# Decay multiplies of a decoder layer: GpSimd's share of each head group from four of ten to all ten

## Chip, core and metric

The kernel runs on one core of a Trainium2 chip. The metric is the device time of one execution in microseconds; the time before is the median of three runs. In the profile PE is TensorE's matmuls (PEld its weight loads), DVE is VectorE, ACT is ScalarE, POOL is GpSimd and SP is SyncE, which issues most DMAs.

## The reference

One decoder layer on `x` of 4 x 512 x 128 in float32: self-attention with 16 heads of 8 dimensions and a power-law decay over the distance, cross attention to 77 context rows, and a mixture of eight experts, each behind a layer norm and each added to its input. Cut to what matters here:

```python
def power_law_mask(n, decay_scale):                      # decay_scale = 0.25
    delta = (i - j).astype(jnp.float32)
    decay = jnp.where(delta > 0, -decay_scale * jnp.log(jnp.maximum(delta, 1.0)), 0.0)
    return jnp.where(j > i, -jnp.inf, decay)

scores = jnp.einsum('bhnd,bhmd->bhnm', Q, K) / jnp.sqrt(jnp.float32(dk))
scores = scores + power_law_mask(N, DECAY_SCALE)[None, None]
attn = jax.nn.softmax(scores, axis=-1)
out = jnp.einsum('bhnm,bhmd->bhnd', attn, V)

x = x + attention(layernorm(x))
x = x + cross_attention(layernorm(x), ctx, mask)
x = x + experts(layernorm(x))
```

The added decay is the logarithm of a factor, so the kernel takes the exponential of the scores first and then multiplies by `max(delta, 1) ** -0.25` (0 above the diagonal). These products are the decay multiplies.

## The kernel before

The four batches run one after the other through a software pipeline. A batch's self-attention has twelve slots of four steps each. Beside the self-attention of batch `s` run the cross attention of the batch before (`c`) and the experts of the one before that (`e`). Each engine has its own queue with this order written out by hand in a function `slot`; semaphores connect them, and an engine never passes an instruction of its queue that waits. After the last batch's twelve slots its cross attention and experts run on as a tail.

A batch's 16 heads are four groups of four (`GROUPS`), three slots each. The causal scores of a group are packed into ten tiles of 128 x 512 float32 (`PIECES`): tiles 0 to 3 in the group's first slot, one a step, 4 to 7 in the second, 8 and 9 at the start of the third (`SETS`). A tile goes through these stations:

- TensorE computes the scores into one of two PSUM banks (`s_scores`), with the row maximum already subtracted by extra rows of the stacks `Qs` and `Ks`.
- ScalarE writes the exponential to `Ps` in SBUF (`s_exp`, line 673).
- GpSimd (`decay_tiles`, line 593) or VectorE (`s_decay`, line 905) multiplies the tile in place by `dec`; both operands are in SBUF. Tiles 0, 3, 5 and 8 of each group are GpSimd's (`POOL_TILES`, line 76). VectorE's come a step after the exponential.
- TensorE multiplies a whole set by the values a slot later (`s_values`), after waits on `dec_dve` and `dec_pool`.

The maxima of the next group are made meanwhile: TensorE computes scores into two banks (`s_max`), VectorE reduces eleven tiles from PSUM (line 881), one or two a step, and TensorE waits for a bank to come free. After the eleventh, in step 1 of a group's second slot, VectorE splits the maxima into three bfloat16 parts by four short instructions, each waiting for the one before (`split`, lines 893 to 899). They are transposed on TensorE, copied by ScalarE (`mxT`), written out and read back into `Qs` by two DMAs on SP's queue, and then the next group's scores can start.

The next batch is prepared in slots 4 to 6: VectorE takes the statistics of `x` (slot 4, step 2), GpSimd computes the reciprocal root (`s_norm_step`, lines 560 and 562, behind slot 4's decays in its queue), VectorE applies it (`xn`, line 838, slot 4, step 3, behind its decays), TensorE transposes and projects, VectorE splits queries and keys into parts (lines 857 to 864), and SP writes them out and reads the stacks back.

GpSimd's queue also holds the values plus bias (`Vs`, line 580) at the start of a batch, the norm of the cross attention and of the experts (`x_norm_step`, lines 585 and 587, after the decays of slots 2 and 11) and a bias sum `xb` (line 569, end of slot 2). VectorE also splits the context's keys (lines 946 to 950, slot 0), the cross queries `qx_part` (lines 962 to 966, slot 3) and the cross maxima (lines 893 to 899, slot 6).

Of the kernel before, what the change touches and what calls it, by code (L numbers as in the profile page):

```python
# [72 lines left out]
X_VALUES = {(8, 3): 0, (9, 1): 1, (9, 3): 2, (10, 3): 3}  # L73
TPG = len(PIECES)
TILES = TPG * len(GROUPS)
POOL_TILES = (0, 3, 5, 8)


def heads(half, e):
# [8 lines left out]
def on_pool(t):  # L88
    return t % TPG in POOL_TILES

# [1439 lines left out]
```

## Time and profile before

| | us |
|---|---|
| median of three runs (595.33 to 597.8) | 596.87 |
| span of the profiled execution | 594.5 |
| VectorE busy | 373.3 |
| of it the 96 decays of line 905 | 74.4 |
| GpSimd busy | 128.9 |
| of it the 64 decays of line 593 | 83.1 |
| TensorE busy | 392.6 |

The profile is one execution. Its span runs from its first to its last instruction; the median of the runs is 2.4 us above it. Mean granted TensorE clock: 0.779 of full speed. A row of the timeline begins with the start in us from the span's start and the duration in us; "x2" means two merged in one row, and the bracket tells how long the engine was idle before and what ended that.

### The profile page before, as it was taken

What the parts mean: (1) busy time and instruction counts of PE and PEld (TensorE: products, weight loads), DVE (VectorE), ACT (ScalarE), POOL (GpSimd) and SP (SyncE); (2) the same over time, 40 slices, a digit from 0 to 9 for tenths busy, and PEclk for the clock granted to TensorE, in tenths of its full rate; (3) what the DMA queues carried; (4) which work ended last, traced back from release to release, by engine and by line L of the source; (5) the groups of instructions that cost most, each with busy time, mean ns of one, the idle gap of its engine ahead of it and who ended that gap; (6) DMA issues with size and microseconds to landing.
All of it is one profiled execution on the core that took longest, in us unless ns stands there. A gap on an engine that the chain in (4) does not pass through costs nothing. (4 is left out here: it accounts for less than half of the span.)

```text
span 594.5 us, 7783 instructions
## 1 busy us (share of the span) xinstructions
PE 392.6 (66%) x2342; PEld 192.9 (32%) x2348; DVE 373.3 (63%) x877; ACT 184.0 (31%) x341; POOL 128.9 (22%) x143
## 2 busy tenths in 40 slices
PE   0416757776666696776755887876877757646366
PEld 0212323333233333432533323432542233430134
DVE  5456877687667768595468667485786357350363
ACT  0200434343322473322312462222325612104220
POOL 3250541243321222320221222231211300000000
PEclk9955977697658699587857598578977977876889
DMA  6171002331042303100503204100500000310000
GB/s 168 65 175 33 3 21 87 70 69 34 27 100 73 86 5 70 32 3 0 142 2 100 58 3 81 20 1 1 123 4 12 2 7 12 81 44 8 0 0 19
DMA packets 24418, 27.36 MB, mean 46 GB/s; under 512 B 9888, under 2 KB 22420, under 8 KB 22932
## 3 DMA queue, kind: packets, MB, share of 16 engines
q1 hardware_dynamic: 22520, 25.78, 17.9%
q10 hardware_dynamic: 1864, 1.18, 0.7%
q8 instruction: 15, 0.25, 0.2%
q14 instruction: 19, 0.16, 0.1%
HBM read 19.34 MB, written 7.61 MB: 45 GB/s over the span
## 5 line engine op out<-in xcount | busy, mean ns | idle before, releaser
L881 DVE TENSOR_REDUCE mx<-bank 128x1 f32<-128x384 f32 (+3 forms) x176 | 107.7, 636 | 83.3 <-PE bank L1178 74.2
L593 POOL TENSOR_TENSOR Ps<-Ps,dec 128x512 f32<-128x512 f32 x64 | 83.1, 1298 | 297.4 <-ACT Ps L673 297.4
L673 ACT ACTIVATE Ps<-bank 128x512 f32<-128x512 f32 x160 | 92.7, 600 | 155.0 <-PE bank L1178 145.9
L1178 PE MATMUL bank<-Ks,Qs 96*128 96x128 bf16 (+3 forms) x256 | 83.3, 367 | 40.3 <-DMA Ks<-k_scr 19.6
L905 DVE TENSOR_TENSOR Ps<-Ps,dec 128x512 f32<-128x512 f32 x96 | 74.4, 791 | 15.1 <-ACT Ps L673 15.1
L1178 PE MATMUL bank<-Qs,Ks 99*128 99x512 bf16 (+3 forms) x256 | 71.4, 356 | 13.2 <-DMA Qs<-mx_scr 5.2
L1178 PE MATMUL bank<-diag_b,id_b 128*128 128x128 bf16 x256 | 59.2, 255 | 0.0
L1178 PE MATMUL bank<-Ps,Vs 128*32 128x256 f32 (+3 forms) x512 | 57.3, 553 | 1.0 <-DVE Ps L905 0.9
L1178 PE MATMUL bank<-xeT,wgu_sb 128*128 128x512 f32 x80 | 53.2, 795 | 5.6 <-ACT atT L641 2.1
L1178 PEld LDWEIGHTS bank<-Ks,Qs 96*128 96x128 bf16 x256 | 28.5, 111 | 81.6 <-issue 36.0
L724 ACT ACTIVATE Px<-bank 128x512 f32<-128x512 f32 x64 | 36.0, 598 | 25.4 <-PE bank L1178 25.4
L1178 PEld LDWEIGHTS bank<-Qs,Ks 99*128 99x128 bf16 x256 | 25.9, 115 | 48.3 <-issue 21.2
L973 DVE TENSOR_REDUCE mxx<-bank 128x5 f32<-128x385 f32 (+1 forms) x48 | 25.9, 576 | 18.2 <-PE bank L1178 17.7
L1178 PE MATMUL bank<-Kx,Qx 99*128 99x77 bf16 x256 | 19.7, 239 | 21.6 <-DVE mxx L973 11.9
L1178 PE MATMUL bank<-Qx,Kx 102*128 102x512 bf16 x64 | 26.1, 458 | 11.6 <-DMA Qx<-mxx_scr 7.9
L1178 PEld LDWEIGHTS bank<-diag_b,id_b 128*128 128x128 bf16 x256 | 29.3, 114 | 6.9 <-issue 3.8
L1178 PE MATMUL bank<-wd_sb,hm 128*128 128x128 f32 x160 | 22.1, 307 | 7.3 <-DVE hm L1046 7.3
L1178 PEld LDWEIGHTS bank<-xeT,wgu_sb 128*128 128x128 f32 x80 | 18.5, 250 | 23.8 <-issue 10.3
L1178 PEld LDWEIGHTS bank<-wd_sb,hm 128*128 128x128 f32 x160 | 21.4, 220 | 9.6 <-issue 6.0
L1178 PEld LDWEIGHTS bank<-Kx,Qx 99*128 99x128 bf16 x256 | 15.3, 122 | 26.6 <-DVE mxx L973 15.5
L742 ACT ACTIVATE th<-bank 128x512 f32<-128x512 f32 x20 | 11.9, 597 | 38.2 <-PE bank L1178 38.2
L1185 PE MATMUL bank<-sq_f,xn 128*128 128x128 f32 x16 | 4.4, 432 | 27.0 <-DVE xn L838 27.0
(149 smaller groups left out, 463.3 us busy)
## 6 DMA issues: line engine op xcount, KB each, us to landing
Qs<-q_scr SPq DMA_DIRECT2D x24, 192.0 KB
Ks<-k_scr SPq DMA_DIRECT2D x24, 192.0 KB
Qx<-qx_scr SPq DMA_DIRECT2D x12, 384.0 KB
q_scr<-q_part SPq DMA_DIRECT2D x4, 384.0 KB, 2.6
k_scr<-k_part SPq DMA_DIRECT2D x4, 384.0 KB, 3.3
qx_scr<-qx_part SPq DMA_DIRECT2D x4, 384.0 KB, 2.5
k_scr<-k_part SPq DMA_DIRECT2D x4, 256.0 KB, 3.5
out<-yo SPq DMA_DIRECT2D x4, 256.0 KB, 3.3
```

Of the source, the lines that this page charges most:

```text
L593: pool.tensor_tensor(Ps[:, t % TPG, :], Ps[:, t % TPG, :], dec[:, kind_of(t), :], ALU.mult).then_inc(dec_pool, 1)
L673: act.activation(Ps[:, t % TPG, :], sc_bank[t % 2][:, :], ACT.Exp, scale=SCALE)\
L724: act.activation(Px[:, t % 8, :], c_bank[u % 2][:, :], ACT.Exp, scale=SCALE)\
L742: act.activation(th[:, :], c_bank[0][:, :], ACT.Tanh, scale=0.5).then_inc(tanh_done, 1)
L881: dve.tensor_reduce(mx[:, qt, g:g + k], mx_bank[n % 2][:, 0:k * w].rearrange("p (h k) -> p h k", k=w), axis=AX_X, op=ALU.max, negate=True) ...
L905: dve.tensor_tensor(Ps[:, t % TPG, :], Ps[:, t % TPG, :], dec[:, kind_of(t), :], ALU.mult).then_inc(dec_dve, 1)
L973: dve.tensor_reduce(mxx[:, qt, h:h + k], c_bank[u % 2][:, 0:k * NK].rearrange("p (h k) -> p h k", k=NK), axis=AX_X, op=ALU.max, negate=Tru ...
L1178: return pe.matmul(dst, lhsT, rhs, start=start, stop=stop, skip_group_check=True)
L1185: last = pe.transpose(mx_bank[0][:, P * t:P * t + P], xn[:, t, :], id_f)
```

## The change

`POOL_TILES` names all ten tiles of a group. `on_pool` is then true for every tile: VectorE's queue issues no decay, GpSimd's issues ten per group in tile order, at the places in its queue where it issued four. The counts that the values wait for follow: `dec_pool` rises by 40 a batch and `dec_dve` never.

```diff
@@ -73,7 +73,7 @@
 X_VALUES = {(8, 3): 0, (9, 1): 1, (9, 3): 2, (10, 3): 3}
 TPG = len(PIECES)
 TILES = TPG * len(GROUPS)
-POOL_TILES = (0, 3, 5, 8)
+POOL_TILES = tuple(range(TPG))
```

## Rows read from the trace of the kernel before

**Rows 1.** Page, part 1: busy us (share of the span) and instructions, by engine.

```profile
PE 392.6 (66%) x2342; PEld 192.9 (32%) x2348; DVE 373.3 (63%) x877; ACT 184.0 (31%) x341; POOL 128.9 (22%) x143
```

**Rows 2.** Windows: us; busy us of PE, PEld, DVE, ACT, POOL; clock, DMA.

```profile
60.00:131.00 71.00, 51.27 (x361) 22.99 (x360) 54.72 (x108) 29.09 (x51) 24.81 (x20) 0.82 0.18 46
...
475.00:594.00 119.00, 71.67 (x341) 37.70 (x342) 52.84 (x178) 22.80 (x43) 3.68 (x7) 0.78 0.09 21
```

**Rows 3.** Timeline, first batch: start us, us, engine, line, operation.

```profile
75.44 1.28 DVE L881 TENSOR_REDUCE mx<-bank 128x1 f32<-128x512 f32 x2
...
76.19 0.39 PE L1178 MATMUL bank<-Ks,Qs 96*128 96x512 bf16 x1 [0.53 <-DVE mx L881]
...
76.64 0.68 DVE L905 TENSOR_TENSOR Ps<-Ps,dec 128x512 f32<-128x512 f32 x1
```

**Rows 4.** Page, part 5: busy us, mean ns | idle us before, releaser.

```profile
L593 POOL TENSOR_TENSOR Ps<-Ps,dec 128x512 f32<-128x512 f32 x64 | 83.1, 1298 | 297.4 <-ACT Ps L673 297.4
...
L905 DVE TENSOR_TENSOR Ps<-Ps,dec 128x512 f32<-128x512 f32 x96 | 74.4, 791 | 15.1 <-ACT Ps L673 15.1
```

**Rows 5.** Line 905 alone: ns min/median/max, and who waited (us, times).

```profile
L905 DVE TENSOR_TENSOR Ps<-Ps,dec x96: 658/683/1760, 61.7 to 474.7; 128x512 f32<-128x512 f32 x96
...
  PE bank L1178: 0.9, 2
```

**Rows 6.** Timeline of VectorE: first and last decay of the path.

```profile
61.66 0.68 DVE L905 TENSOR_TENSOR Ps<-Ps,dec 128x512 f32<-128x512 f32 x1
...
474.73 0.83 DVE L905 TENSOR_TENSOR Ps<-Ps,dec 128x512 f32<-128x512 f32 x1
```

**Rows 7.** Line 593 alone: ns min/median/max.

```profile
L593 POOL TENSOR_TENSOR Ps<-Ps,dec x64: 1256/1268/1823, 59.8 to 473.7; 128x512 f32<-128x512 f32 x64
```

**Rows 8.** Timeline, first group: first and last exponentials, values of its first set.

```profile
59.10 0.60 ACT L673 ACTIVATE Ps<-bank 128x512 f32<-128x512 f32 x1 [5.78 <-PE bank L1178]
...
65.83 1.68 ACT L673 ACTIVATE Ps<-bank 128x512 f32<-128x512 f32 x3 [0.92 <-PE bank L1178]
...
64.40 1.07 PE L1178 MATMUL bank<-Ps,Vs 128*32 128x512 f32 x8
```

**Rows 9.** Timeline of VectorE and GpSimd at two places.

```profile
66.23 2.96 DVE L905 TENSOR_TENSOR Ps<-Ps,dec 128x512 f32<-128x512 f32 x3
...
66.99 1.65 POOL L593 TENSOR_TENSOR Ps<-Ps,dec 128x512 f32<-128x512 f32 x1 [1.33 <-ACT Ps L673]
...
67.44 1.75 DVE L905 TENSOR_TENSOR Ps<-Ps,dec 128x512 f32<-128x512 f32 x1
...
68.61 1.72 POOL L569 TENSOR_TENSOR xb<-xin,brow 128x512 f32<-128x512 f32 x1
...
222.62 1.27 POOL L593 TENSOR_TENSOR Ps<-Ps,dec 128x512 f32<-128x512 f32 x1 [1.78 <-ACT Ps L673]
...
222.80 1.12 DVE L893 CAST mx_part<-mx 128x16 bf16<-128x16 f32 x1 [0.22 <-DVE mx L881]
```

**Rows 10.** Line 893 alone: ns min/median/max.

```profile
L893 DVE CAST mx_part<-mx x16: 174/316/1116, 51.2 to 453.0; 128x16 bf16<-128x16 f32 x16
```

**Rows 11.** Timeline of VectorE: the first instruction of two splits.

```profile
65.38 0.32 DVE L893 CAST mx_part<-mx 128x16 bf16<-128x16 f32 x1
...
428.51 0.68 DVE L893 CAST mx_part<-mx 128x16 bf16<-128x16 f32 x1
```

**Rows 12.** Timeline of GpSimd and VectorE, start of the second batch.

```profile
133.44 2.48 POOL L593 TENSOR_TENSOR Ps<-Ps,dec 128x512 f32<-128x512 f32 x2
...
136.66 0.22 DVE L946 TENSOR_TENSOR kx_r<-kx_f,kx_part 128x77 f32<-128x77 f32 x1
```

**Rows 13.** Timeline of GpSimd and VectorE at the first norm step in the loop.

```profile
81.38 0.55 POOL L560 TENSOR_TENSOR ve<-mv,eps_sb 128x4 f32<-128x4 f32 x1 [2.54 <-DVE mv L831]
...
83.34 1.26 POOL L593 TENSOR_TENSOR Ps<-Ps,dec 128x512 f32<-128x512 f32 x1
...
83.51 1.95 DVE L838 TENSOR_SCALAR xn<-xin,mv,rstd 128x128 f32<-128x128 f32 x4 [1.02 <-POOL rstd L562]
```


## The prediction

> **What bounds the kernel now.** I read the page's busy shares first [rows 1]. No engine is full: TensorE 66%, VectorE 63%, ScalarE 31%, GpSimd 22%. With nothing full, a microsecond taken from VectorE counts only where somebody waits for it just then. The windows by stretch come next [rows 2]: after 60 us of start-up a first batch of 71 us, then three longer ones, and from 475 us a tail without any self-attention. VectorE is busiest in the first batch, 54.7 of 71 us, and GpSimd is busy for 24.8 us there. That batch runs without another batch's cross attention beside it, so its tiles come fastest. The timeline shows the knot [rows 3]: VectorE runs two maxima, a decay, two maxima, a decay, with no idle time, and TensorE waits 0.53 us for a maximum bank before it can go on.
>
> **What comes off VectorE.** 96 decays go, 74.4 us in all [rows 4], 683 ns in the median [rows 5]. To see how much counts I followed the timeline back from the start of the tail: each instruction to what released it, or to the one before it on its engine. This path goes through 28 of the 96 decays: 6 in the first batch (3.6 us), 5 in the second (5.3), 9 in the third (6.7), 7 in the fourth (5.5) and the last one of all (0.75), from the one at 61.66 to the one at 474.73 us [rows 6]. That is 21.8 us, which includes long ones of up to 1.76 us. I take it whole: **-21.8**. It is the most that can be gained, since another path may stand close behind. The other 68 decays (about 53 us) lie beside TensorE's work.
>
> **What GpSimd gets.** 96 more decays at 1,268 ns [rows 7] are 122 us; it goes from 129 to some 250 us of 594, so the total has room. The burst does not. A head group is ten tiles, 12.7 us on GpSimd; ScalarE delivers the first group's ten exponentials between 59.10 and 67.51 us [rows 8]. GpSimd, starting at 59.8, would end the tenth at 72.5 us, and `xb` behind it at 73.8, as the next group's tiles arrive. From the first tile of a dense group to its end GpSimd has a backlog. Over the whole span its 64 decays come with 297.4 us of idle time ahead of them [rows 4], 4.6 us each, most of it after the first batch; there a backlog forms only in bursts, above all in each batch's last group.
>
> The values matmuls run a slot behind: today TensorE waits 0.9 us for a decay in all [rows 5]. In the first group the fourth tile would end at 64.9 us, half a microsecond after the values start on its set today, 64.40 [rows 8]; with two or three such sets in the first batch, and a slot of cover later, I cost that at nothing. If the cover went everywhere it would be half a microsecond for each of 48 sets, which belongs to the third rival. The wait on `dec_dve` becomes one that is met from the start: nothing. ScalarE writes a tile of `Ps` only after the values of the group before, so it meets no new wait of its own.
>
> **The price: one path for two engines.** At 222.62 us a decay runs on GpSimd [rows 9]; the cast that opens the split of the maxima is issued at 222.80 and takes 1.12 us instead of its shortest 0.174 [rows 10]. It ends with GpSimd's decay. At 66 us the two take turns [rows 9]: VectorE runs three decays, GpSimd's tile comes at 66.99 and takes 1.65 us for want of the path, VectorE's third then takes 1.75, and the `xb` queued on GpSimd 1.72 after it. So whoever waits goes next, and an instruction queued behind does not pass it. Maxima, which read PSUM, take 1.28 us for two [rows 3], beside a decay as alone.
>
> The Trainium skill (SBUF — State Buffer, Summary: rules for kernel authors) says that when VectorE and GpSimd contend in this way the second to issue fully blocks until the first finishes, and to schedule whichever is off the critical path. The trace agrees with the blocking (1.12 us for 0.174). By that advice the change is wrong, since the long holder then stands against short VectorE steps that are on the path; with the blocking the sum comes out as below, without it as in the first rival.
>
> *Splits.* Each group's maxima are split by four short dependent instructions (lines 893 to 899) in step 1 of a slot, when the group's first decays are queued. Then comes a transpose, a copy and two DMAs before the next group's scores. Against a backlog the first waits half a decay (0.63 us) and each of the three others up to one more (1.26), as GpSimd takes the path in between. Six of the sixteen fall on a backlog, the first at 65.38 us and the last at 428.51 [rows 11]: three in the first batch and one in each later one. Bounds per split: 0.28 us (twice what the first one waits today, its median of 316 less 174 ns) and 0.63 + 3 x 1.26 = 4.4. I take two turns of the three, 3.1, less what these six wait today (0.14 to 0.94 us, mean 0.5): **+15.6**; bounds 0 and +23.4.
>
> *Keys of the context.* After the value rows `Vs`, four tiles are due together in batches two to four; today two remain, at 133.44 us [rows 12]. Lines 946 to 950, then free at 0.2 us each, meet the backlog. Bounds 0 and 3 x 1.26 = 3.8 a batch; I take 1.5: **+4.5**.
>
> *Other instructions that read only SBUF on the path*: `xn` (four instructions, today held from 83.51 to 85.46 by one decay, with two behind the norm later [rows 13]), `qx_part`, the split of the cross maxima, `qk_r`. Eleven places at 0 to 1.27 us; I take 0.55 each, **+6**, bounds 0 and +14.
>
> **The norm step.** `s_norm_step` stands in GpSimd's queue behind slot 4's tiles. Today only tile 5 is among them and the queue waits 2.54 us for the statistics [rows 13]. Afterwards tiles 4 to 7 are ahead. In the first batch, with the exponentials as they come, the fourth ends at 84.0 us instead of a norm start at 81.38: 2.6 us, for which VectorE's `xn` and behind it TensorE's transposes wait, and then the next batch's projections. In the other batches the tiles come early enough (under 0.9 us late, and covered by a wait for the query stack). **+2.6**; bounds 0 and 5. In slots 2 and 11, `x_norm_step` comes a tile later: a microsecond where mean and variance are late anyway or `xn2` still waits for a maximum; nothing, 1 us each if that cover goes.
>
> **Sum.** -21.8 + 15.6 + 4.5 + 6 + 2.6 = +6.9 us on the span of 594.5, so 601.4. The median of the runs is 596.9, 2.4 above the span, which I add: 603.8, about 604. With all prices at their lower bounds it would be 575; with all at the upper (23.4 + 11.4 + 14 + 5 - 21.8 = +32), 629.
>
> **The rivals.** About 0.5% (3 us) is what a measurement of this kernel can tell from no change.
>
> *Fewer turns, and a faster kernel.* If GpSimd has drained when the splits begin, as it has where exponentials lie far apart, the price is some 6 us of waits plus 2.6 for the norm: -13, or 584. Its place is the six splits. It decides when the port waits on the path fall below 21.8 - 2.6 = 19.2 us, about fifteen decays of 1.27; my sum has 26. For it speaks that GpSimd is idle most of the span and that more than half of the price rests on a backlog worked out from today's spacing; against it that VectorE's relief brings the exponentials closer together. Chance 0.22.
>
> *Even.* Port waits at 62 to 85% of mine, 594 to 600: the relief is paid back in port waits. Chance 0.18.
>
> *GpSimd sets the pace.* VectorE's short steps wait for the whole backlog, three to five decays, or each set's values wait for it too. Then the six splits cost 3.9 to 5.5 us each, 23 to 33 in place of 15.6: 612 to 621. The turns at 66 us speak against it. Chance 0.12.
>
> My own case, slower by a per cent or so (600 to 612), has 0.48. So faster 0.22, same 0.18, slower 0.60. The range from 590 to 617 leaves out some half of the faster rival's room and the slower end of the last one's.
>
> **What the profile afterwards would show.** VectorE's busy time falls by less than 74 us, to between 305 and 320, because its short instructions grow; GpSimd's rises to about 250. The casts of line 893 and the three behind it should have means near 1 us instead of 0.2 to 0.46, most in the first batch. GpSimd's decays stay at 1.27 us, with runs of four and more without idle time. The norm at the end of slot 4 of the first batch starts 2 to 5 us later against its group. The tail from its start on keeps its 119 us within one. The prediction is wrong if the splits stay below 1 us each: then the path lost its 22 us for nothing. It is wrong the other way if maxima from PSUM slow down, or TensorE's values begin to wait for GpSimd in every group.

## The result, and the profile after

The changed kernel takes **620.12 us** (median of four runs, 619.35 to 623.75) against 597.18 for the kernel before, timed beside it: the medians are 22.9 us apart, and the ratio of the runs is 1.042 (95% interval 1.037 to 1.047). Medians here are over all executions of a kernel, ratios leave out the few slow ones. Slower was forecast, but 604 us, in a range that ended at 617. The profiled execution spans 621.9 us, 27.4 more than before.

The page of the changed kernel, part 1 (busy us, share of the span, instructions), and the group of GpSimd's decays from its part 5:

```profile
PE 397.7 (64%) x2348; PEld 197.0 (32%) x2348; DVE 357.3 (57%) x781; ACT 185.6 (30%) x341; POOL 242.5 (39%) x239
...
L593 POOL TENSOR_TENSOR Ps<-Ps,dec 128x512 f32<-128x512 f32 x160 | 200.9, 1280 | 219.2 <-ACT Ps L673 218.8
```

GpSimd did what was forecast: 160 decays at a mean of 1,280 ns, where 64 had 1,298 [rows 4]. VectorE did not. It lost 96 decays, 74.4 us, and its busy time fell only from 373.3 [rows 1] to 357.3. The window of the changed kernel's first batch (us; busy us of PE, PEld, DVE, ACT, POOL; clock, DMA) says it again: 71 us long with 54.72 us of VectorE and 24.81 of GpSimd before [rows 2], it is now 79 us long with nearly as much VectorE and twice the GpSimd.

```profile
60.00:139.00 79.00, 51.84 (x344) 23.37 (x343) 52.47 (x80) 28.53 (x50) 52.33 (x43) 0.79 0.14 38
```

So VectorE's other instructions have grown. The groups by line, with shapes kept apart, show which. Of the changed kernel, the split of the maxima first, then four of the other groups that grew (busy us, mean ns | idle us before):

```profile
L893 DVE CAST mx_part<-mx 128x16 bf16<-128x16 f32 x16 | 7.6, 477 | 2.0 <-DVE mx L881 1.7
L895 DVE TENSOR_TENSOR mx_r<-mx,mx_part 128x16 f32<-128x16 f32 x16 | 17.8, 1111 | 0.5
L897 DVE CAST mx_part<-mx_r 128x16 bf16<-128x16 f32 x16 | 13.9, 871 | 0.5
L899 DVE TENSOR_TENSOR mx_part<-mx_r,mx_part 128x16 bf16<-128x16 f32 x16 | 12.8, 803 | 0.6
...
L838 DVE TENSOR_SCALAR xn<-xin,mv,rstd 128x128 f32<-128x128 f32 x16 | 14.8, 1298 | 6.0 <-POOL rstd L562 6.0
...
L962 DVE TENSOR_TENSOR qx_r<-qx_f,qx_part 128x512 f32<-128x512 f32 x4 | 4.8, 1202 | 2.6 <-ACT qx_part L705 2.6
...
L895 DVE TENSOR_TENSOR mxx_r<-mxx,mxx_part 128x64 f32<-128x64 f32 x4 | 3.9, 984 | 0.1
...
L950 DVE TENSOR_TENSOR kx_part<-kx_r,kx_part 128x77 bf16<-128x77 f32 x4 | 1.9, 488 | 0.1
```

The same split groups of the kernel before:

```profile
L893 DVE CAST mx_part<-mx 128x16 bf16<-128x16 f32 x16 | 7.3, 456 | 2.0 <-DVE mx L881 1.7
L895 DVE TENSOR_TENSOR mx_r<-mx,mx_part 128x16 f32<-128x16 f32 x16 | 4.8, 301 | 0.5
...
L899 DVE TENSOR_TENSOR mx_part<-mx_r,mx_part 128x16 bf16<-128x16 f32 x16 | 2.8, 175 | 0.5
L897 DVE CAST mx_part<-mx_r 128x16 bf16<-128x16 f32 x16 | 2.8, 174 | 0.6
```

Together 17.7 us have become 52.1, and it is the second to the fourth instruction that grew, not the first. The waits on it, in the list of waits (us in total, times, longest), of the kernel before and then of the changed one:

```profile
PE bank L1220 <- DVE mx_part L899: 7.9, 6, 2.7
```

```profile
PE bank L1220 <- DVE mx_part L899: 28.7, 13, 4.4
```

The other groups grew far less: the context's keys by 2.3 us, `xn` by 2.9, `qx_part` by 3.0, the split of the cross maxima by 3.3, the cast of the queries by 1.1, in all 12.6; what else grew comes to 2.7. These sums do not add up to the engine's busy time, in which records that overlap count once: all groups together are 397.7 us before and 373.1 after, against 373.3 and 357.3 busy.

How a split meets GpSimd's queue can be read in the second slot of one group of the third batch, which GpSimd enters from a long idle time. Timeline of the changed kernel (start us, us):

```profile
313.26 0.60 ACT L673 ACTIVATE Ps<-bank 128x512 f32<-128x512 f32 x1 [8.97 <-PE bank L1178]
...
313.93 4.97 POOL L593 TENSOR_TENSOR Ps<-Ps,dec 128x512 f32<-128x512 f32 x4 [7.46 <-ACT Ps L673]
314.15 1.08 ACT L673 ACTIVATE Ps<-bank 128x512 f32<-128x512 f32 x2 [0.29 <-issue]
...
315.16 0.17 DVE L893 CAST mx_part<-mx 128x16 bf16<-128x16 f32 x1 [0.22 <-DVE mx L881]
...
315.37 1.12 DVE L895 TENSOR_TENSOR mx_r<-mx,mx_part 128x16 f32<-128x16 f32 x1
315.66 1.68 ACT L673 ACTIVATE Ps<-bank 128x512 f32<-128x512 f32 x3 [0.43 <-PE bank L1178]
...
316.52 1.19 DVE L897 CAST mx_part<-mx_r 128x16 bf16<-128x16 f32 x1
317.74 1.19 DVE L899 TENSOR_TENSOR mx_part<-mx_r,mx_part 128x16 bf16<-128x16 f32 x1
...
318.99 0.40 PE L1220 MATMUL bank<-id_b,mx_part 128*128 128x128 bf16 x4 [2.28 <-DVE mx_part L899]
```

And the same group in the kernel before:

```profile
292.92 0.60 ACT L673 ACTIVATE Ps<-bank 128x512 f32<-128x512 f32 x1 [8.85 <-PE bank L1178]
...
293.80 1.08 ACT L673 ACTIVATE Ps<-bank 128x512 f32<-128x512 f32 x2 [0.29 <-issue]
...
294.48 1.27 POOL L593 TENSOR_TENSOR Ps<-Ps,dec 128x512 f32<-128x512 f32 x1 [8.51 <-ACT Ps L673]
...
295.32 1.68 ACT L673 ACTIVATE Ps<-bank 128x512 f32<-128x512 f32 x3 [0.43 <-PE bank L1178]
...
298.25 0.17 DVE L893 CAST mx_part<-mx 128x16 bf16<-128x16 f32 x1 [0.22 <-DVE mx L881]
...
298.87 0.18 DVE L899 TENSOR_TENSOR mx_part<-mx_r,mx_part 128x16 bf16<-128x16 f32 x1
```

GpSimd had been idle for 7.46 us, and in the kernel before for 8.51; the exponentials come in the same rhythm in both, six within 4.1 us. Four decays then queue for 5 us, and the split comes in the middle of them. The cast slips in where one decay ends and the next begins; each of the three instructions behind it, which needs the one before, finds the next decay running and waits it out: 1.12, 1.19, 1.19 us for work of 0.17. Of the sixteen splits the first, at 51 us, comes ahead of all decays. The other fifteen, each from the start of its first instruction to the end of its fourth, take 18.5 us in all in the kernel before (0.8 to 1.8 each) and 53.0 in the changed one (2.2 to 4.9 each). Of their 45 instructions behind a first one, 36 take 1.12 to 1.19 us, where the kernel before has two.

So close a sequence of exponentials is no condition. One group of the fourth batch is among the sparsest, with 18.8 us from the exponential of its tile 4 to the end of that of its tile 9. GpSimd comes to tile 5 from 6.13 us of idle time there and has only two decays together, tiles 5 and 6, and the split still takes 2.18 us, against 1.17 in the kernel before. Timeline of the changed kernel:

```profile
408.72 2.50 POOL L593 TENSOR_TENSOR Ps<-Ps,dec 128x512 f32<-128x512 f32 x2 [6.13 <-ACT Ps L673]
...
409.48 0.54 DVE L893 CAST mx_part<-mx 128x16 bf16<-128x16 f32 x1 [0.21 <-DVE mx L881]
410.06 1.19 DVE L895 TENSOR_TENSOR mx_r<-mx,mx_part 128x16 f32<-128x16 f32 x1
411.28 0.17 DVE L897 CAST mx_part<-mx_r 128x16 bf16<-128x16 f32 x1
```

### The profile page after: what moved, and what is told of

The parts are those of the page before. It is cut to its first block and busy times, and to the rows that moved or that the text cites. A ratio compares the mean times of both kernels' runs of the same rounds, so it can differ in the third digit from the quotient of the medians.

```text
span 621.9 us, 7765 instructions
## 1 busy us (share of the span) xinstructions
PE 397.7 (64%) x2348; PEld 197.0 (32%) x2348; DVE 357.3 (57%) x781; ACT 185.6 (30%) x341; POOL 242.5 (39%) x239
## 5 line engine op out<-in xcount | busy, mean ns | idle before, releaser
L593 POOL TENSOR_TENSOR Ps<-Ps,dec 128x512 f32<-128x512 f32 x160 | 200.9, 1280 | 219.2 <-ACT Ps L673 218.8
L881 DVE TENSOR_REDUCE mx<-bank 128x1 f32<-128x384 f32 (+3 forms) x176 | 109.0, 639 | 113.7 <-PE bank L1178 108.1
L1178 PE MATMUL bank<-Ks,Qs 96*128 96x128 bf16 (+3 forms) x256 | 85.9, 378 | 44.9 <-DVE mx L881 24.7
L1178 PE MATMUL bank<-Qs,Ks 99*128 99x512 bf16 (+3 forms) x256 | 73.2, 364 | 10.3 <-ACT Ps L673 3.6
L1178 PE MATMUL bank<-diag_b,id_b 128*128 128x128 bf16 x256 | 61.4, 263 | 0.0
L1178 PE MATMUL bank<-xeT,wgu_sb 128*128 128x512 f32 x80 | 50.2, 757 | 3.5 <-ACT atT L641 2.1
L724 ACT ACTIVATE Px<-bank 128x512 f32<-128x512 f32 x64 | 36.1, 598 | 27.4 <-PE bank L1178 27.3
L973 DVE TENSOR_REDUCE mxx<-bank 128x5 f32<-128x385 f32 (+1 forms) x48 | 26.1, 578 | 20.9 <-PE bank L1178 20.3
L585 POOL TENSOR_TENSOR vex<-mvx,eps_sb 128x4 f32<-128x4 f32 x8 | 1.6, 204 | 90.8 <-DVE mvx L831 90.8
L1178 PE MATMUL bank<-Kx,Qx 99*128 99x77 bf16 x256 | 20.8, 247 | 20.6 <-DVE mxx L973 10.1
L1178 PE MATMUL bank<-Qx,Kx 102*128 102x512 bf16 x64 | 26.1, 464 | 11.7 <-DMA Qx<-mxx_scr 8.9
L913 DVE RECIPROCAL denx<-bank 128x32 f32<-128x32 f32 x8 | 2.9, 356 | 43.8 <-PE bank L1349 42.2
L1220 PE MATMUL bank<-id_b,mx_part 128*128 128x128 bf16 x64 | 7.6, 253 | 28.7 <-DVE mx_part L899 28.7
L641 ACT ACTIVATE mxT<-bank 12x512 bf16<-12x512 bf16 x16 | 9.3, 584 | 51.8 <-PE bank L1220 51.8
```

The source lines that it names most:

```text
L585: pool.tensor_tensor(vex[:, :], mvx[:, :, 1], eps_sb[:, :], ALU.add).then_inc(x_rstd, 1)
L593: pool.tensor_tensor(Ps[:, t % TPG, :], Ps[:, t % TPG, :], dec[:, kind_of(t), :], ALU.mult).then_inc(dec_pool, 1)
L641: act.activation(dst, src, ACT.Copy).then_inc(signal, 1)
L724: act.activation(Px[:, t % 8, :], c_bank[u % 2][:, :], ACT.Exp, scale=SCALE)\
L881: dve.tensor_reduce(mx[:, qt, g:g + k], mx_bank[n % 2][:, 0:k * w].rearrange("p (h k) -> p h k", k=w), axis=AX_X, op=ALU.max, negate=True) ...
L913: dve.reciprocal(d[:, :, :], v[:, :, 16:32:8]).then_inc(steps, 1)
```

## Experiments

Two theories stood at the start. A: the price is paid at the path that VectorE shares with GpSimd, above all in the splits. B: GpSimd as a queue sets the pace (values, norm), or the relief was never there. In the later runs the two letters stand for the two readings that the run is to tell apart, as its expectation says. Ratios are against the kernel before, timed on the same chip (median 597.67 for runs 1, 2, 3 and 6, 596.72 for 4, 5, 7 and 8, 596.29 for the last four).

**1. The relief alone.** The kernel before, with VectorE's decays cut to one column of 512, so their scaling is left out; GpSimd keeps its four tiles.

```diff
-dve.tensor_tensor(Ps[:, t % TPG, :], Ps[:, t % TPG, :], dec[:, kind_of(t), :],
+dve.tensor_tensor(Ps[:, t % TPG, 0:1], Ps[:, t % TPG, 0:1], dec[:, kind_of(t), 0:1],
```

> The kernel before, with VectorE's six decays of a group cut to one column each and GpSimd's four left whole (so most of the decay is left out): the relief without the port's price. Theory A (the path loses its 22 us of decays and the changed kernel pays them back, and 23 more, in port waits): 575 to 582 us. Theory B (another path stands close behind, the relief is worth little and the price is little more than the measured 23 us): 590 to 597.

580.09 us, ratio 0.970 (0.963 to 0.976): **-17.6 us**, as A had it. The relief is real. It is not the whole relief, since the 96 cut decays still take their place on VectorE:

```profile
L905 DVE TENSOR_TENSOR Ps<-Ps,dec 128x1 f32<-128x1 f32 x96 | 22.0, 242 | 18.7 <-ACT Ps L673 18.5
```

The run takes 52.4 of their 74.4 us away. If the 28 on the path have this mean of 242 ns, 6.8 us of its 21.8 remain and 15.0 go (an estimate); the kernel gained 17.6. So the run does not show that 21.8 was too much.

**2. The port alone.** The kernel before, whole, plus what GpSimd would get: six multiplies a group into a tile that nobody reads.

```diff
...
+                    else:
+                        pool.wait_ge(idle_done, START + DVE_N * b + applied_before(t, False) - 1)
+                        pool.tensor_tensor(idle_t[:, :], dec[:, kind_of(t), :], dec[:, kind_of(t), :],
+                                           ALU.mult).then_inc(idle_done, 1)
```

> The kernel before, with all its decays where they were, and GpSimd running six more multiplies of the same size per group into an idle tile, in the order of the tiles: the port's price without the relief, and no decay on GpSimd that a values matmul waits for except the four. Theory A (port): as after plus the relief lost, 630 to 645 us, with splits of 3 to 4 us. Theory B (GpSimd's decays come too late for the values and the norm step): 600 to 612, since the values still get six of ten tiles from VectorE.

635.42 us, ratio 1.068 (1.058 to 1.077): **+37.8 us** from work whose result nobody waits for, in A's range. GpSimd's own decays and norm steps stand behind it in the queue, but no values matmul waits for GpSimd, and `xn` waits 4.4 us for the reciprocal root as before. Three of its split groups:

```profile
L901 DVE TENSOR_TENSOR mx_r<-mx,mx_part 128x16 f32<-128x16 f32 x16 | 12.3, 767 | 0.6
L899 DVE CAST mx_part<-mx 128x16 bf16<-128x16 f32 x16 | 12.0, 748 | 2.0 <-DVE mx L887 1.7
...
L905 DVE TENSOR_TENSOR mx_part<-mx_r,mx_part 128x16 bf16<-128x16 f32 x16 | 9.7, 609 | 0.6
```

The two halves, -17.6 and +37.8, make +20.2, near the measured 22.9. That is a rough check only, and in part luck: the fifteen splits take 39.2 us here, where the changed kernel has 53.0, and VectorE's own decays, which the changed kernel does not have, grow by 9.7 us.

**3. The split first.** The changed kernel, with GpSimd held before tiles 4 to 7 until the group's split is done.

```diff
...
+                if s % 3 == 1 and max_stage(s, last):
+                    n, grp = max_group(b, s)
+                    pool.wait_ge(mx_split, START + 16 * n + 4 * grp + 4)
```

> The changed kernel, with GpSimd waiting for a group's split before it starts on the second set (tiles 4 to 7): the four short instructions meet an idle port, but the decays come later than in the changed kernel. Theory A (port at the splits): 590 to 598 us, splits near 1 us each. Theory B (late decays, GpSimd's queue sets the pace): 622 to 632, slower than the changed kernel.

618.82 us, ratio 1.033 (1.026 to 1.041): the gain did not come, though the splits are clean at 0.8 us each. The list of waits shows what took its place:

```profile
POOL Ps L596 <- DVE mx_part L902: 79.9, 13, 10.1
...
DVE xn L841 <- POOL rstd L562: 15.0, 4, 4.8
PE bank L1181 <- POOL Ps L596: 11.4, 10, 2.4
```

GpSimd stood still for 79.9 us, up to 10.1 at once, and TensorE's values and the norm now waited for it. Both theories' ranges missed. Holding the long engine back cost as much as the clean splits gained; the run alone could not tell A from B.

**4. The second set on VectorE.** GpSimd takes tiles 0 to 3, 8 and 9; the tiles that queue when the split runs are VectorE's.

```diff
-POOL_TILES = (0, 3, 5, 8)
+POOL_TILES = (0, 1, 2, 3, 8, 9)
```

> Tiles 0 to 3, 8 and 9 on GpSimd, tiles 4 to 7 on VectorE: six decays of a group on GpSimd, none of them queued while the maxima are split. Theory A (what counts is whether a decay runs on GpSimd while the four split instructions run): splits near 1 us each, sum 13 to 17 us, and 585 to 595 us, below the kernel before. Theory B (what counts is how many decays GpSimd has): half way between before and after, 604 to 612.

599.96 us, ratio 1.003 (0.998 to 1.007). The splits are clean (12.1 us for the fifteen) and VectorE has 32 decays fewer, and still nothing is gained. It lies between the two theories' ranges, so the length of the split alone does not set the time.

**5. The first set on GpSimd.** As 4, with tiles 0 to 3 only (`POOL_TILES = (0, 1, 2, 3)`).

> Four tiles of a group on GpSimd as in the kernel before, but tiles 0 to 3 instead of 0, 3, 5 and 8. Theory A (port at the splits, and the decays of tiles 1 and 2 between VectorE's maxima are 13 of the 28 on the path): splits near 0.9 us, 582 to 592 us. Theory B (the number of tiles counts, not which): 594 to 600, as before.

595.81 us, ratio 0.999 (0.994 to 1.004): no change, as B had it, although the splits, 13.1 us, are 5.4 shorter than before. Run 10 comes back to this.

**6. The split away from the shared path.** The changed kernel, with the four instructions of the split written as reductions over one element, which have one input. The remainders are copied instead of subtracted, so the maxima are kept to bfloat16 only.

```diff
-                    split(mx, mx_r, mx_part, mx_split, 16 * b + 4 * grp)
+                    split_by_reduce(mx, mx_r, mx_part, mx_split, 16 * b + 4 * grp)
...
+                return dve.tensor_reduce(dst, one(x), axis=AX_X, op=ALU.max)
```

> The changed kernel, with the four instructions of each self-attention split replaced by reductions over a dimension of one, which have one input and no two-port form (the remainders are not subtracted, so the subtracted maxima are wrong by a rounding): everything on GpSimd stays. Theory A (port at the splits): 586 to 596 us, split near 0.9 us. Theory B (late decays): 615 to 622, unchanged.

592.05 us, ratio 0.995 (0.990 to 0.999): **-28.1 us** against the changed kernel, from 64 short instructions. A's range held it. GpSimd's queue is as it was, so this is the run that decides for A; what it leaves out of the computation is put back in run 8. The fifteen splits take 12.0 us.

**7. The norm ahead.** The changed kernel, with the norm's GpSimd step issued ahead of the decays of tiles 4 to 7.

```diff
-                    decay_tiles(s, i)
                     if i == 4 and not last:
                         s_norm_step(s + 1)
+                    decay_tiles(s, i)
```

> The changed kernel with the norm step of the next batch moved in GpSimd's queue ahead of slot 4's four decays instead of behind them: the norm's term of the sum alone. Theory A (2.6 us, in the first batch, as the prediction has it; two more decays of tiles 8 and 9 then meet the four instructions of xn less): 614 to 619 us. Theory B (the norm step waits behind the decays in every batch and is a main cause): 600 to 612. If GpSimd, waiting for the statistics, delays the second set instead: 622 to 628.

621.47 us, ratio 1.039 (1.033 to 1.045): no gain over the change as it was, short of even A's small one. The norm step does start earlier, in the first batch 7.6 us behind its group's first exponential instead of 12.2, but `xn` then runs among the decays and takes 20.5 us in all instead of 14.8. The norm's place in the queue is no main cause.

**8. The exact split away from the path.** All three parts exact, by six reductions: beside each value stands its negated part, and a sum over the pair gives the remainder.

```diff
...
+                        (pa[0], one(mx[:, :, :, 0]), ALU.max, False),
+                        (mx[:, :, :, 1], one(pa[0]), ALU.max, True),
+                        (mx_r[:, :, :, 0], mx[:, :, :, :], ALU.add, False),
+                        (pa[1], one(mx_r[:, :, :, 0]), ALU.max, False),
+                        (mx_r[:, :, :, 1], one(pa[1]), ALU.max, True),
+                        (pa[2], mx_r[:, :, :, :], ALU.add, False))):
```

> The changed kernel with the whole three-part split done by six reductions that have one input (copies over a dimension of one, remainders as a sum over a pair of value and negated part), all ten decays on GpSimd. Theory A: six short instructions of 0.2 us instead of four, so 0.4 us more per group than the run with four reductions (592), 592 to 600 us. Theory B (that run was fast because its maxima lacked the remainders): 612 to 622.

595.44 us, ratio 0.999 (0.995 to 1.003): **-24.7 us** against the changed kernel, as A had it. Run 7, whose splits take 48.5 us and whose times were taken in the same set as these, is 26.0 us slower. Two of the six groups, and TensorE's wait for the split:

```profile
L906 DVE TENSOR_REDUCE mx_r<-mx 128x16 f32<-128x32 f32 x16 | 3.0, 186 | 0.6
...
L906 DVE TENSOR_REDUCE mx_part<-mx 128x16 bf16<-128x16 f32 x16 | 2.7, 170 | 2.0 <-DVE mx L881 1.8
```

```profile
PE bank L1237 <- DVE mx_part L906: 9.1, 6, 5.0
```

Each split takes 1.22 us, all fifteen 18.4: the length of the kernel before, with none of the waits on GpSimd. TensorE waits 9.1 us for it, where the changed kernel has 28.7 and the kernel before 7.9. The Trainium skill (SBUF — State Buffer, Who interferes with whom) says that on trn2 a `tensor_reduce` never contends with GpSimd, and that a cast can, and an operation with both inputs in SBUF does where GpSimd reads SBUF. The trace agrees: 170 ns as a reduction, up to 1,206 ns as a cast of the same data.

**9 to 12. Combinations** with this exact split: the kernel before (9), tiles 0 to 3 on GpSimd (10), all ten tiles and the norm ahead (11), tiles 0 to 5 and 9 on GpSimd (12, `POOL_TILES = (0, 1, 2, 3, 4, 5, 9)`).

> The kernel before with the exact split written as one-input reductions. The fifteen splits inside the loop took 18.5 us there in the kernel before and about 15 us would be left with no meeting on the port at all, so both theories expect 591 to 598 us; a time below 590 would mean that the port cost the kernel before more than its splits show.

596.51 us, ratio 1.000 (0.996 to 1.003). As expected: its fifteen splits keep their length, 18.4 us for 18.5, so there was nothing to win. It is the control for run 8: the new form of the split is worth nothing by itself.

> GpSimd takes tiles 0 to 3, VectorE six tiles, and the split is made of one-input reductions. Theory A (the splits are nearly all of the loss, the decays' place of computing otherwise matters little): 590 to 596 us, no better than the kernel before by more than its splits give. Theory B (taking the early tiles from VectorE is a gain that the splits hid): below 588 us.

603.84 us, ratio 1.015 (1.009 to 1.021): both theories missed. It is run 5 with another split, and there the new form makes the split longer: 18.4 us for fifteen instead of 13.1. These 5.3 us are nearly all of the 5.5 by which the span is longer; outside the split VectorE's groups agree with run 5's to about 1 us each. That the longer split is the cause is not shown by a run of its own. Run 9 has splits of the same length and is 7.3 us faster, so the first four tiles seem to be a worse choice for GpSimd than 0, 3, 5 and 8, which run 5's shorter splits hid. Why they are worse stays open.

> All ten decays on GpSimd, the exact split as one-input reductions, and the norm's GpSimd step issued ahead of the decays of tiles 4 to 7. Theory A (what is left of the loss, 12.5 us, is partly the normalisation that waits for its reciprocal root, 9.6 us of waits in the run with the rounded split): 585 to 591 us. Theory B (the rest lies in the other instructions that meet GpSimd at the port, not in the queue): 593 to 598 us.

598.77 us, ratio 1.005 (1.001 to 1.009), 3.3 more than run 8. That is 0.8 above B's range and far from A's. VectorE's wait for the reciprocal root fell from 9.6 us there to 5.9, but `xn` then ran among the decays:

```profile
L838 DVE TENSOR_SCALAR xn<-xin,mv,rstd 128x128 f32<-128x128 f32 x16 | 20.5, 1660 | 5.9 <-POOL rstd L562 5.9
```

Its 14.7 us in run 8 became 20.5. So the norm step left one queue, and `xn` behind it met the other: the decays on the shared path, much as B had argued.

> GpSimd takes tiles 0 to 5 and 9, VectorE 6, 7 and 8, and the split is made of one-input reductions. Theory A (GpSimd's queue is what holds the rest back, so a shorter one keeps the relief): 583 to 591 us. Theory B (the relief shrinks with the tiles that VectorE takes back and the rest of the loss shrinks with it): 592 to 598 us.

**590.08 us**, ratio 0.991 (0.987 to 0.994): with the whole computation kept, the one version here that is clearly under both kernels, by 6.2 us or 0.9% under the kernel before; A's range held it. Beside run 8 it gives three tiles back to VectorE, 8 and two of the second set. Which of the two counts was not taken apart.

## Why the prediction was wrong in size

*Splits, +15.6: here the prediction failed, at the step "Six of the sixteen fall on a backlog".* All fifteen of the loop did. The price of one was right: 3.1 us less a mean of 0.5 was forecast, 2.6; the growth is 34.5 us over fifteen, 2.3 each. Not all of it lay on the path. What the splits cost the kernel is 24.7 us by run 8, which leaves them their old length, and 28.1 by run 6, which also shortens them.

The count was wrong because it looked for dense groups. "4.6 us each" of idle time ahead of GpSimd's decays [rows 4] and "a backlog forms only in bursts" are true, but two tiles are burst enough, and every group brings them at about the time of its split. In the kernel before, the exponentials of tiles 5 and 6 start 0.5 to 1.0 us apart in all sixteen groups, less than one decay of 1.27 us, so on GpSimd the second would queue behind the first. The fifteen splits start from 0.1 us before to 4.0 us after the start of the second of these exponentials. That could be read before the change, at the sparse places too: six exponentials take 4.1 us at 293 us, behind 8.5 us of idle time, where GpSimd needs 7.6 us for six, and at 386 us, in one of the sparsest groups, tiles 5 and 6 still come like this:

```profile
385.79 0.60 ACT L673 ACTIVATE Ps<-bank 128x512 f32<-128x512 f32 x1 [1.54 <-PE bank L1178]
...
386.64 0.60 ACT L673 ACTIVATE Ps<-bank 128x512 f32<-128x512 f32 x1 [0.26 <-PE bank L1178]
...
387.22 0.54 DVE L893 CAST mx_part<-mx 128x16 bf16<-128x16 f32 x1 [0.21 <-DVE mx L881]
```

The forecast sign, means "near 1 us" for the split's instructions, came true for the last three (803 to 1,111 ns), but it does not follow from six splits of sixteen: two full decays over three instructions in six splits alone would give about half of that.

*The clock.* In the profiled executions the mean granted clock is 0.772 in the changed kernel, 0.803 in run 6 and 0.804 in run 8 (0.779 before), and TensorE is busy for 397.7, 377.0 and 377.5 us. So part of the gain may have come with a faster TensorE; how much was not taken apart. A higher clock alone does not make it: run 5 had 0.799 and no gain.

*Everything else, -21.8 + 4.5 + 6 + 2.6 = -8.7.* Run 8 has the splits at their old length and all the rest of the change, and it measures -1.3 (ratio 0.999, 0.995 to 1.003). So these terms together were some 7 us too favourable, and the runs do not tell which of them. The relief was not measured whole (run 1). With run 1's 17.6 the prices beside the splits would be 16.3 us, with the forecast's 21.8 they would be 20.5, against 13.1 forecast. Five groups of VectorE outside the split grew by 12.6 us, the keys by 2.3 and the others by 10.3, where +4.5 and +6 were forecast; how much of it lies on the path is not shown. With the splits clean, waits that were costed at little or nothing appear: in run 8 the values wait 5.5 us for GpSimd, 0.8 in the changed kernel, and `xn` 9.6 us for the reciprocal root.

Of the norm the size was near and the reason not. From the first exponential of its group to its start went 8.8 us before (72.57 to 81.38 [rows 13]) and 12.2 now. In the changed kernel's timeline it waits for the statistics, not behind decays:

```profile
83.54 1.12 DVE L895 TENSOR_TENSOR mx_r<-mx,mx_part 128x16 f32<-128x16 f32 x1
...
87.02 0.86 DVE L826 BATCH_NORM_STATS2 stats<-xin 128x6 f32<-128x128 f32 x4
```

```profile
88.38 0.20 POOL L560 TENSOR_TENSOR ve<-mv,eps_sb 128x4 f32<-128x4 f32 x1 [1.31 <-DVE mv L831]
```

The split ahead of the statistics on VectorE made them late. That the norm cost the kernel 2.6 us is not shown: run 7 started it earlier and gained nothing.

*The sum.* Of the 16 us between +22.9 and +6.9, about 9 are the splits (24.7 for 15.6) and about 7 the other terms. Both parts come from run 8, so that they add up is no further check.

*What was right.* Taking turns on one path, in blocks of one decay; maxima from PSUM that stay as they were (109.0 us for 107.7); decays at 1.27 us. The third rival's range, 612 to 621, holds the time, but that is luck: it had six splits at 3.9 to 5.5 us each or values that wait, and fifteen grew by 2.3 each, while TensorE's values waited 0.8 us for GpSimd in all. VectorE's busy time was forecast at 305 to 320, where the sum's own prices make 325 (373.3 - 74.4 + 26.1), and measured at 357.3: mainly the splits, which grew by 34.4 us. Some 9 us are only records that overlap less, as the group sums above show.

*The tail.* It was to stay within 1 us; from the last exponential to the end it took 120.9 us before and 123.9 after. In eleven of the twelve experiments too it is 122.2 or more, run 9 with the decays as before among them, so it does not follow from where the decays run; its cause was not looked for.

## What to carry to other kernels

Before giving an engine more work on a shared path, look at what the other engine runs in the very microseconds in which that work will queue, in a sparse stretch as well as the densest: here average idle time hid it, and two long instructions in a row were enough. A chain of short dependent instructions is a bad partner, since here most links paid a whole long instruction each. Take the chain off the path (another form of the same operation) before moving the long work; holding the long engine back moved the wait here instead of removing it.

## What the runs showed of the hardware beyond what was expected

The chain's first instruction meets a decay at any point of its run and takes 0.17 to 1.21 us; 36 of the 45 later ones in the fifteen splits take 1.12 to 1.19, nearly a whole decay. Between two queued decays of GpSimd one instruction of VectorE gets in, never two in the timelines shown. GpSimd does not pay for it, 1,280 ns a decay against 1,298 before, while the means of VectorE's three later links went from between 174 and 301 ns to between 803 and 1,111. And 96 multiplies whose result nobody reads, 111.6 us on an engine that was 22% busy, cost the kernel 37.8 us.
